# Attention ahead of the experts, routed weights cast DRAM to DRAM early, shared experts last with the combine in them

## What was changed

The order becomes layernorm, Q and K, V with the routing beside it, attention, routed experts, shared experts. The 16 routed experts' weights are cast once from f32 to bf16, DRAM to DRAM, in 128 pieces (8 for each expert): 12 are issued in the layernorm stage, 40 beside Q and K, 8 beside V, 68 in the attention stage. The routed blocks have 128 slots in place of 256; there are 79 of them, and they load the bf16 copies. Wq and Wk come in another layout and are cast by the DMA, as Wv is, with four and two buffers. The layernorm uses bn_stats, three input buffers and evacuations of 512 columns. In the attention stage VectorE scales the probabilities and makes every third evacuation of the transposed ones; GpSimd only issues DMAs. The attention output goes to DRAM as bf16. The 16 shared blocks (256 tokens) come last; in the first eight VectorE adds three gathered routed outputs and x, in the last eight the fourth, and there ScalarE applies silu and VectorE multiplies with the attention output and adds x.

The diff, cut to its core:

```diff
 
 
-BT = 256
-HB = BT // 128
+BT = 128
...
 
+
+
+    NPC = NR * 8
+    PC_LN, PC_QK, PC_V = 12, 52, 60
+
+    def precast(g_, lo, hi):
+        for pc in range(lo, min(hi, NPC)):
+            if pc >= 4:
+                g_.wait_ge(L.sem(f"pc{pc % 4}"), 16 * (pc // 4))
+            e, c = divmod(pc, 8)
+            src, dst = (w1t[c], w1c[c]) if c < 4 else (w2t[c - 4], w2c[c - 4])
+            i = g_.dma_start(out=dst[e * 128:(e + 1) * 128, :],
+                             in_=src[(2 + e) * 128:(3 + e) * 128, :])
+            L.inc(f"pc{pc % 4}", i, 16)
+
...
             prol(g)
             for ot in range(NT):
-                g.wait_ge(L.sem("p1_xn"), ot + 5)
-                i = g.dma_start(out=xnr_d[ot * 128:(ot + 1) * 128, :], in_=xn32[ot % 2][:])
-                L.inc(f"p1_xr{ot % 2}", i, 16)
+                tt = ot + 4
+                g.wait_ge(L.sem("p1_xn"), tt + 1)
+                i = g.dma_start(out=xnr_d[ot * 128:(ot + 1) * 128, :], in_=xn32[tt % 3][:])
+                L.inc(f"p1_xr{tt % 3}", i, 16)
+                g.wait_ge(L.sem("p1_ev"), 4 * (tt + 1))
+                i = g.tensor_copy(out=xnT[:, :, ot * 128:(ot + 1) * 128], in_=xnT32[ot % 2][:])
+                L.inc("p1_bf", i, 1)
+                precast(g, min(ot, PC_LN), min(ot + 1, PC_LN))
...
-            L.inc("p1_scm", i, 1)
+            for tt in range(NTA):
+                v.wait_ge(L.sem(f"p1_xd{tt % 3}"), 16 * (tt // 3 + 1))
+                for q in range(4):
+                    v.bn_stats(out=bnst[tt % 2][:, q, :], in_=xb[tt % 3][:, q * 512:(q + 1) * 512])
+                v.drain()
+                if tt >= 2:
+                    v.wait_ge(L.sem("p1_sd"), tt - 1)
...
+            for ck in range(NCK):
+                if ck >= 4:
+                    g_.wait_ge(L.sem("p2_mm"), lastg[ck - 4] + 1)
+                i = g_.dma_start(out=wbf[ck % 4][:].rearrange("p dc f -> p (dc f)"),
+                                 in_=wqk[chunks[ck] * 128:(chunks[ck] + 1) * 128, :])
+                L.inc(f"p2_wd{ck % 4}", i, 16)
+                n0, n1 = (ck * (PC_QK - PC_LN) // NCK, (ck + 1) * (PC_QK - PC_LN) // NCK)
+                precast(g_, PC_LN + n0, PC_LN + n1)
+                if ck >= NCK - 2:
+                    load_wv(g_, ck - NCK + 2)
...
+
+
+
+        @block.tensor
+        def _(t):
+            prol(t)
+            for gv in range(4 * NTA):
+                do, tt = divmod(gv, NTA)
+                if tt == 0:
+                    t.wait_ge(L.sem(f"v_wd{do % 2}"), 32 * (do // 2 + 1))
+                if gv == 12:
+                    prefix_counts(t)
+                if gv in (16, 20, 24, 28):
+                    if gv > 16:
+                        t.wait_ge(L.sem("r_gte"), (gv - 16) // 4)
+                    gates_T(t, (gv - 16) // 4)
+                if gv >= 3:
+                    t.wait_ge(L.sem("v_ev"), gv - 2)
+                for dc in range(DC):
+                    i = t.matmul(psv[gv % 3][:], xnT_sl(tt, dc), wvb[do % 2][:, dc, :],
+                                 start=(dc == 0), stop=(dc == DC - 1))
...
                     L.inc("r_sct", i, 16)
+            g.wait_ge(L.sem("v_mm"), NTA)
+            load_wv(g, 2)
+            precast(g, PC_QK, PC_V)
+            g.wait_ge(L.sem("v_mm"), 2 * NTA)
+            load_wv(g, 3)
             g.wait_ge(L.sem("r_bi"), 1)
             for k in range(NBK):
...
+            precast(g_, PC_V, NPC)
+            for q in range(4):
+                g_.wait_ge(L.sem(f"pc{q}"), L.n(f"pc{q}"))
+            for g in range(4):
                 i = g_.indirect_dma_start(
-                    out=yg[z % 3][:], out_offset=None, in_=y_d,
-                    in_offset=bass.IndirectOffsetOnAxis(ap=slot_i[:, r, qt:qt + 1], axis=0))
-                L.inc(f"a_yg{z % 3}", i, 16)
-
...
                                      axis=AX.X, negate=True)
                     L.inc("a_mx", i, 1)
+                j = u - 2
+                if 0 <= j < NU and j % 3 == 0:
+                    v.wait_ge(L.sem("a_tmm"), j + 1)
+                    if j >= 2:
+                        v.wait_ge(L.sem("a_avm"), j - 1)
+                    i = v.tensor_copy(out=ptb[j % 2][:], in_=pspt[j % 2][:, 0:640])
+                    L.inc("a_ptv", i, 1)
                 j = u - 1
                 if 0 <= j < NU:
                     v.wait_ge(L.sem("a_ex"), j + 1)
+                    v.reciprocal(out=rcx[j % 2][:], in_=smx[j % 2][:])
+                    v.drain()
                     if j >= 2:
-                        v.wait_ge(L.sem("a_pan"), j - 1)
-                    i = v.reciprocal(out=rcx[j % 2][:], in_=smx[j % 2][:])
-                    L.inc("a_rc", i, 1)
-                v.drain()
-                c = u - 4
-                if 0 <= c < 16 * NT:
-                    z, pc = divmod(c, 4)
-                    qt, r = divmod(z, KR)
...
+
+    NS5 = 2 * NT // 2
+    NALL = NBK + NS5
...
+
+            def load_w1(n, g):
+                if n >= 1:
+                    g_.wait_ge(L.sem("p5_hmm"), FCN * (n - 1) + W1G[g][1])
+                dst = wb1[g][:].rearrange("p dc f -> p (dc f)")
+                if n < NBK:
+                    i = g_.indirect_dma_start(
+                        out=dst, out_offset=None, in_=w1c[g],
+                        in_offset=bass.IndirectOffsetOnAxis(ap=widx[:, n:n + 1], axis=0),
+                        bounds_check=last_row, oob_is_err=False)
+                else:
+                    e = (n - NBK) // (NS5 // 2)
+                    i = g_.dma_start(out=dst, in_=w1t[g][e * 128:(e + 1) * 128, :])
+                L.inc(f"p5_w1d{g}", i, 16)
...
+            load_x(0)
+            for n in range(NALL):
+                m = n - NBK
+                if m < 0 or m % (NS5 // 2) == 0:
+                    if n >= 1:
+                        for g in range(4):
+                            load_w1(n, g)
+                    if n + 1 < NBK:
+                        load_x(n + 1)
+                    for do in range(4):
+                        load_w2(n, do)
+                if m == 0:
+                    for q in range(2):
+                        g_.wait_ge(L.sem(f"p5_yst{q}"), 16 * len(range(q, NBK, 2)))
+                if m >= 0:
...
+                m = n - NBK
+                width = 128 if m < 0 else 256
+                for g, (lo, hi) in enumerate(W1G):
+                    t.wait_ge(L.sem(f"p5_w1d{g}"), 16 * wload(n))
+                    for fc in range(lo, hi):
+                        gh = n * FCN + fc
+                        if gh >= 3:
+                            t.wait_ge(L.sem("p5_hev"), gh - 2)
...
+                            i = t.matmul(psh[gh % 3][:, :width],
+                                         wb1[g][:, dc, (fc - lo) * 128:(fc - lo + 1) * 128],
+                                         xgT[:, dc, :] if m < 0 else xt5[:, dc, :],
+                                         start=(dc == 0), stop=(dc == DC - 1))
+                        L.inc("p5_hmm", i, 1)
+                if n + 1 < NBK:
...
+            def add_routed(p, i_, r):
+                z = yg_of(p, i_, r)
+                a = acc[i_ % 4]
+                v.wait_ge(L.sem(f"f_yg{z % 3}"), 16 * (z // 3 + 1))
+                if r == 0:
+                    i = v.tensor_single_scalar(out=a[:], in_=yg[z % 3][:],
+                                               scalar=gate[:, r, i_:i_ + 1], op=ALU.mult)
+                else:
+                    i = v.scalar_tensor_tensor(out=a[:], in0=yg[z % 3][:],
+                                               scalar=gate[:, r, i_:i_ + 1], in1=a[:],
+                                               op0=ALU.mult, op1=ALU.add)
+                L.inc("f_yu", i, 1)
+                v.drain()
...
+                        for r in range(3):
+                            add_routed(p, i_, r)
+                        v.wait_ge(L.sem(f"f_x{i_ % 2}"), 16 * (i_ // 2 + 1))
+                        i = v.scalar_tensor_tensor(out=acc[i_ % 4][:], in0=x5[i_ % 2][:],
+                                                   scalar=stats[:, i_ + 4, 1:2],
+                                                   in1=acc[i_ % 4][:],
+                                                   op0=ALU.mult, op1=ALU.add)
+                        L.inc("f_xu", i, 1)
+                    else:
+                        v.wait_ge(L.sem(f"f_al{i_ % 4}"), 16 * (i_ // 4 + 1))
+                        add_routed(p, i_, 3)
+                if p == 1 and j >= 1:
+                    finish(2 * j - 2)
+                    finish(2 * j - 1)
+                v.drain()
+                for do in range(4):
+                    for hf in range(2):
+                        gy = nymm(NBK + m) + 2 * do + hf
+                        v.wait_ge(L.sem("p5_ymm"), gy + 1)
+                        a = acc[(2 * j + hf) % 4][:, do * 512:(do + 1) * 512]
+                        i = v.tensor_tensor(out=a, in0=psy[gy % 3][:], in1=a, op=ALU.add)
+                        L.inc("p5_yev", i, 1)
+            finish(NT - 2)
```

(210 more changed lines are left out.)

949 lines of the change are left out of this document (358 added, 591 removed).

## The computation

```python
xn = layernorm(x)
# attention
q, k, v = heads(xn @ Wq.T), heads(xn @ Wk.T), heads(xn @ Wv.T)
q, k = rope(q), rope(k)
s = softmax(where(0 <= i - j < 512, q @ k.T * scale, min)) @ v
s = s @ Wo.T
# mixture of experts
out = xn + sum(relu(xn @ shared_w1[n] + shared_b1[n]) @ shared_w2[n] + shared_b2[n] for n in (0, 1))
scores = sigmoid(xn @ centroids.T) + bias
vals, idx = top_k(scores, 4)
gating = scatter(vals, idx) / sum(vals)
for e in range(16):
    out += (relu(xn @ routed_w1[e] + routed_b1[e]) @ routed_w2[e] + routed_b2[e]) * gating[:, e]
x = x + s * silu(out)
```

## Baseline

| | us |
|---|---|
| time before, median of 3 runs | 5388.46 (5374.12 to 5655.36) |
| the profiled execution's own time | 5397.85 |
| its span | 5396.3 |
| spans of the eight cores | 5333.1 to 5396.3 |
| TensorE busy, whole span | 4248.8 (79%) |
| VectorE busy | 1464.8 (27%) |
| ScalarE busy | 1203.6 (22%) |
| GpSimd busy | 1620.3 (30%) |
| GpSimd, scaling the probabilities (L1111, x256) | 591.4 |
| routed weight loads, GpSimd issues (L856 and L870) | x188 and x188 |

### One profiled run, no edit

How to read it: one execution, slowest core, us unless ns; L and a number is a source line. 1 busy time by engine, 2 the same in 40 slices (tenths; PEclk the granted TensorE clock), 3 DMA queues, 4 the chain that set the end, 5 groups by cost and what they waited for, 6 DMA issues and landing times.

```text
span 5396.3 us, 76240 instructions; the slowest of 8 cores (5333.1 to 5396.3 us)
## 1 busy us (share of the span) xinstructions
PE 4248.8 (79%) x28063; PEld 2675.9 (50%) x28348; DVE 1464.8 (27%) x2227; ACT 1203.6 (22%) x2844; POOL 1620.3 (30%) x1380
## 2 busy tenths in 40 slices
PE   4552199977868989978999899989899976666666
PEld 2431044433335656646666666656666655444443
DVE  2112066540001101111111112111111115666665
ACT  4442022221111111101111111111111104455554
POOL 0002533322110000012222222222222217888886
PEclk9999999988889999989999999999999996998988
DMA  3340233222135373478897988799973234444443
GB/s 109 98 117 24 57 107 106 91 79 67 62 80 86 55 125 57 70 142 163 168 184 172 209 181 187 169 198 187 207 152 88 80 96 165 159 152 165 155 154 112
DMA packets 239555, 679.51 MB, mean 126 GB/s; under 512 B 68283, under 2 KB 134331, under 8 KB 189515
## 3 DMA queue, kind: packets, MB, share of 16 engines
q0 software_dynamic: 102896, 405.05, 37.5%
q1 hardware_dynamic: 136301, 269.57, 15.0%
HBM read 1402.86 MB, written 203.50 MB: 298 GB/s over the span
## 4 chain that ended last, share of the span: by engine, by line
PE 58%; DMA 18%; POOL 10%; issue 7%; ACT 3%; DVE 2%; DVEq 1%; another core or an unknown queue 1%; SPq 0%; POOLq 0%; ACTq 0%
PE psy L926 18%; PE psh L912 16%; DMA wb<-w2t,widx 13%; PE psq L663 9%; POOL pan L1111 6%; PE psv L779 5%; PE psw L1183 2%; PE pssc L327 2%; DMA vst<-wvT 2%; PE pst L341 1%; POOL xs L1122 1%; POOL inv_d L539 1%; PE psx L894 1%; DVEq L1214 1%
## 5 line engine op out<-in xcount | busy, mean ns | idle before, releaser
L926 PE MATMUL psy<-wb,hT 128*128 128x512 bf16 x5418 | 1249.3, 389 | 208.3 <-DMA wb<-w2t,widx 128.3
L926 PEld LDWEIGHTS psy<-wb,hT 128*128 128x128 bf16 x5544 | 541.2, 100 | 884.6 <-issue 294.3
L912 PE MATMUL psh<-xgT,wb 128*128 128x256 bf16 x8272 | 910.7, 273 | 0.2 <-issue 0.2
L912 PEld LDWEIGHTS psh<-xgT,wb 128*128 128x128 bf16 x8272 | 808.7, 98 | 104.7 <-issue 0.7
L973 DVE COPY ystg<-psy 128x512 f32<-128x512 f32 x504 | 348.3, 692 | 1866.3 <-PE psy L926 1030.6
L946 ACT ACTIVATE hT<-psh,b1r 128x256 bf16<-128x256 f32 x517 | 244.7, 473 | 1871.3 <-PE psh L912 1871.3
L1111 POOL TENSOR_SCALAR pan<-pa,rcx 128x640 bf16<-128x640 bf16 x256 | 591.4, 2316 | 194.0 <-DVE rcx L1212 192.2
L663 PE MATMUL psq<-xnT,wbf 128*128 128x512 bf16 x2007 | 460.7, 380 | 171.0 <-POOL wbf L644 169.0
L870 POOL DMA_INDIRECT wb<-w2t,widx x188 | 188.1, 1001 | 901.5 <-PE psy L926 888.8
L663 PEld LDWEIGHTS psq<-xnT,wbf 128*128 128x128 bf16 x2048 | 200.5, 98 | 411.7 <-issue 170.9
L856 POOL DMA_INDIRECT wb<-w1t,widx x188 | 188.1, 1000 | 706.0 <-PE psh L912 685.5
(11 more groups left out here) (146 smaller groups left out, 3742.3 us busy)
## 6 DMA issues: line engine op xcount, KB each, us to landing
y_d<-ystg SPq DMA_DIRECT2D x94, 1024.0 KB, 5.9
acc_d<-ystg POOLq DMA_DIRECT2D x32, 1024.0 KB, 11.3
xb<-x_own SPq DMA_DIRECT2D x16, 1024.0 KB, 8.8
acc_d<-xn SPq DMA_DIRECT2D x16, 1024.0 KB, 4.8
wst<-wqT SPq DMA_DIRECT2D x16, 1024.0 KB, 6.1
wst<-wkT SPq DMA_DIRECT2D x16, 1024.0 KB, 6.1
vst<-wvT SPq DMA_DIRECT2D x64, 256.0 KB, 3.0
acc<-acc_d SPq DMA_DIRECT2D x16, 1024.0 KB, 8.0
```

The source lines that it names most:

```text
L912: i = t.matmul(psh[gh % 3][:, :BT], wb1[g][:, dc, (fc - lo) * 128:(fc - lo + 1) * 128], rhs, start=(dc == 0), stop=(dc == DC - 1))
L926: i = t.matmul(psy[gy % 3][:], hT[:, fc, hf * 128:(hf + 1) * 128], wb2[do][:, fc, :], start=(fc == 0), stop=(fc == FCN - 1 and n >= NSB // 2))
```

## Timing with the edit

Change in run time: +3.7%.

| | before | after |
|---|---|---|
| time, median, us | 5432.85 (5374.12 to 5655.36) | 5709.56 (5564.18 to 5931.55) |
| the profiled execution's span, us | 5396.3 | 5603.9 |
| TensorE busy, us | 4248.8 | 3887.0 |
| GpSimd busy, us | 1620.3 | 1116.4 |
| DMA's software queue, share of 16 engines | 37.5% | 49.7% |

The changed kernel is slower: the ratio of its time to that of before is 1.0369, 95% interval 1.0231 to 1.0506. Some executions of either kernel fall into a slower state with a lower TensorE clock on one die; the medians hold them, the ratio leaves them out.

The account below looks back on a forecast made before the run. Each stretch had its own limit, attention's being the casts' DMA time. Early stages 1220, attention 780 and experts 2650 summed to 4650 us, against 5388 before; predicted 4660 us, range 4480 to 4940.

Parts of the forecast that it names:

- what a cast costs: Attention stage: one expert's weights, 23 MB of f32, take about 70 us, so 68 pieces, 8.5 experts, take 595 us.
- adding the casts as the larger of two times: Attention: engines need some 650 us without GpSimd's work; casts 595 plus keys, values and Wo 150 set it, taken as 780.
- Q and K: 600 forecast: Q and K stage: matmuls stay, with casts beside them, about 600 us.
- Layernorm and routing: Early stages: wider evacuations and more buffers bring layernorm from 400 to about 220 us; routing's 210 us goes under V.
- Experts: 2650 forecast: Routed and shared experts: 79 blocks of 128 slots 1660 us, shared blocks, exposed loads and switches 990, together 2650.
- V: 370 forecast: V stage: matmuls stay, with casts beside them and routing under it, about 370 us.
- The other side: Whole kernel slower: DRAM-to-DRAM casts take twice as long; attention 1350, Q and K 850, switches +500, about 5550 us; chance 0.02.

## Review

### Why the prediction was wrong

It forecast 4660 us and a gain of 14%; measured were a ratio of 1.0369, interval 1.0231 to 1.0506, and 5604 us in the profiled execution. By stage, on the slowest core, attention came 583 us over its forecast, Q and K 279, V 172, layernorm 59, and the experts 129 under theirs.

**The main cause of the outcome is the weight casts DRAM to DRAM.** With them taken out, and the routed blocks loading f32 as before, the changed kernel took 4952 us (4920 when profiled): the rest of the change gains 8 to 9%, and the casts lose more than that. They save 543 us in the routed stage (1720 us with them, 2263 without) and attention ends 1249 us later with them (3083 against 1834; 86 of these in the layernorm, 337 in Q and K, 80 in V and the rest in attention), a loss of 706 us net. They spare no DRAM traffic, they double it: before, a routed weight was read once as f32, 369 MB in all; now it is read as f32, written as bf16 and read as bf16, 369 + 185 + 185 MB.

**The term that was mis-sized: what a cast costs.** The prediction took 70 us an expert from a stretch in which weights were cast from DRAM into SBUF, 23 MB read in some 70 us. A cast DRAM to DRAM writes 11.5 MB to DRAM besides. Alone at the kernel's start the 128 pieces took 1714 us, 107 us an expert. An f32 copy of 6.29 MB of DRAM traffic took 19.3 us, a bf16 copy of 3.15 MB 9.6 and a cast of 3.15 MB into SBUF 9.3: all at 326 to 339 GB/s a core, counting what is read and what is written. The old stretch had told the rate (23 MB in 70 us is 330 GB/s); it was read as a price for an expert instead of a price for a byte. The Trainium skill, page HBM Reference, section Specifications (TRN2), gives each of two cores that share a stack about 358 GB/s. The measured 323 to 339 are a little below that.

**The second step that failed: adding the casts as the larger of two times.** For attention the prediction took 780 us: 595 for the casts and 150 for the stage's other loads, with some margin, and the engines' 650 hidden in it. Measured were 1363: 62 to start, 948 with casts running, in which TensorE worked 238 us, and 353 for what was left. The engines alone needed only 557 (measured without casts), so that side was even better than forecast. The stage's own small DMAs did not get through: TensorE waited 369.5 us for Q tiles and 324.3 us for an eviction that waited for stores of the output; a store of 128 KB that was issued while casts ran landed after a median of 161 us, one issued after the last cast after 1.7. With one cast outstanding in place of four, attention ran beside the casts in 575 us, then waited 482.5 us for the last of them; the kernel took 5298 us. So depth starved the stage, and throughput set the floor under it.

**Q and K: 600 forecast, 879 measured, 542 without casts.** Stores of 128 KB, of which half land within 2.5 us, had now and then to wait out the casts and loads ahead of them, 11.8 us to 38.2 us in the stretch that was read, and two staging buffers cover 7 us. One cast outstanding in place of four (855 us) and six staging buffers in place of two (824 us) each gave little. The stage moves some 225 MB through DRAM, near 700 us by the measured rate (an estimate), so by that rate no reordering inside it could have reached 600. What the time above 700 is stays open.

**Layernorm and routing: right in kind.** Without casts the layernorm took 193 us where about 220 were forecast, with them 279; the 210 us of routing did disappear under V.

**Experts: 2650 forecast, 2521 measured, right and on the safe side.** A block of 128 slots took 20.9 us where 21 were forecast, 128-column matmuls stepping by 59 ns. The shared blocks, exposed loads and switches of experts, forecast at 990 together, took 870: 801 in the shared stage and 69 in the routed one beyond its 79 blocks. TensorE waited 22 us in all for the copied weights.

**V: 370 forecast, 542 measured, explained in part.** On the slowest core V took 542 us at a mean clock of 0.76, on a core of the other die 387 at 0.88. With the casts taken out one die was slow too, 461 us at 0.80 against 310 at 0.95, and TensorE's waits for nothing that the profile shows were the same, 138 us with casts and 139 without on the slow die, none on the other. The 8 casts in the stage add some 80 us, mostly waits for stores of V (77 us in place of 7). The 155 us between the dies are most of what lies between a tie (5353 us on core 0) and the measured loss. What lowers the clock and stops TensorE there stays open.

**The other side was named and priced too low in chances.** The prediction's way to end slower said that a cast writes as well as reads and put attention at 1350 us and Q and K at 850. Measured were 1363 and 879. Only its 500 us for the switches did not come. Its parts were also added up wrongly: 4650 with attention at 1350, Q and K at 850 and 500 more for the switches is 5970 us and not 5550, so that its total came close to the measured 5604 by luck. Its 1350 for attention was partly luck too: it took a cast at twice the old price, 140 us an expert, where 107 were measured, and by the same sum 107 give 8.5 x 107 + 150 = 1060; the other 300 came from attention's own work that was left over when the casts ended (353 us), which it did not name. It had the main mechanism and gave it a chance of 0.02, though the price was at hand: bytes read plus bytes written, divided by the rate of the old stretch.

### What to carry to other kernels

Price a transfer by all the bytes it moves in DRAM, both sides, at the rate that a full stretch of the same kernel shows: a staging pass that reads f32 and writes bf16 costs 1.5 times the read. Here it took 1714 us of DRAM time and saved 543 in the routed stage; whether such a copy pays when it is read more than once was not tried. When a bulk transfer is put beside a stage, its time doesn't hide behind the stage's engines if the stage's own small loads and stores queue behind it: sum the DRAM bytes of both, and try one bulk piece outstanding. Here one was as fast for the bulk alone as four (13.3 and 13.4 us a piece) and let attention run in 575 us beside it, but it gained nothing in Q and K. Idle engines in a stage (TensorE worked 595 of 966 us) don't tell that its DRAM time is free: 68 pieces need 911 us of it by themselves.

### What the runs showed of the hardware

- All four kinds of bulk transfer, with all cores at it, ran at 323 to 339 GB/s of DRAM traffic a core, casting or not, into SBUF or DRAM.
- Small DMAs on SyncE's queue did not slip past bulk on GpSimd's queue. Stores of the attention output, 128 KB, that were issued while four casts were outstanding landed after 38.9 to 172.2 us, median 161.1; with one outstanding the median was 9.9 us and the most 22.6; without casts 1.7 and 18.3. The Trainium skill, page DMA: Bandwidth & Descriptors, section Queues, rings and completion order, says that an engine goes round its queue rows packet by packet; from that one would expect a small store to get through sooner than these runs show. Whether DRAM or the DMA engines hold it up was not tried.
- One cast outstanding moves as much as four: 13.3 us a piece at a DMA share of 0.75, 13.4 at a share of 1.00, with nothing else running. So a DMA share near 1 does not tell how much is moved.
- With six stores allowed to be outstanding, SyncE's DMA instruction itself took up to 43.3 us to issue (median 0.36), where with two allowed it took at most 0.38. That this is why more staging buffers gained so little is a guess; it was not tried apart.
